# The first expert stage of a one-launch sandwich network: routing weights applied in front of the down projection, expert sums kept in one PSUM bank, and the dummy matmuls ahead of it made with real f32 weights

**Profile.** One profiled execution on the slowest core, in us unless ns is written; L12 is line 12 of the kernel. 1 busy time (PEld: TensorE's weight loads), 2 busy tenths in 40 slices (PEclk: granted clock), 3 DMA queues, 4 the chain that ended last, 5 costly groups with the idle time before them and its releaser, 6 DMA issues.

```text
span 326.0 us, 7822 instructions; the slowest of 8 cores (320.5 to 326.0 us)
## 1 busy us (share of the span) xinstructions
PE 280.8 (86%) x3182; PEld 189.7 (58%) x3182; DVE 183.4 (56%) x546; ACT 149.5 (46%) x270; POOL 23.8 (7%) x47
## 2 busy tenths in 40 slices
PE   2787977998888997999899989987989999987883
PEld 1445763654536555899565547554547777775352
DVE  4357796526356546121464464754746695884564
ACT  5336452564622463655324545523535684431360
POOL 4001120100000003200000010000021000010110
PEclk9999996999979999999999999999997599999998
DMA  7999999300000000000000000000000000000000
GB/s 186 303 334 334 328 334 349 135 2 0 2 2 0 2 2 1 3 0 2 0 0 2 2 2 2 0 4 2 1 1 4 2 2 2 2 4 2 1 2 16
DMA packets 2307, 19.33 MB, mean 59 GB/s; under 512 B 224, under 2 KB 864, under 8 KB 1376
## 3 DMA queue, kind: packets, MB, share of 16 engines
q1 hardware_dynamic: 2272, 18.84, 17.9%
HBM read 18.71 MB, written 0.13 MB: 58 GB/s over the span
## 4 chain that ended last, share of the span: by engine, by line
PE 66%; DVE 20%; ACT 6%; issue 5%; DMA 2%; DVEq 1%; SPq 0%; ACTq 0%
PE PS L324 9%; PE PS L1767 6%; PE PS L1788 5%; PE PS L1296 3%; PE PS L1215 3%; PE PS L1179 2%; PE PS L1306 2%; PE PS L2159 2%; PE PS L944 2%; PE PS L1272 2%; PE PS L945 2%; DMA masks<-in_masks 2%; PE PS L2127 2%; DVE turned L1410 1%; PE PS L2147 1%
## 5 line engine op out<-in xcount | busy, mean ns | idle before, releaser
L324 PE MATMUL PS<-masks 128*128 128x512 bf16 x186 | 52.4, 404 | 9.0 <-DMA masks<-in_masks 1.4
L182 ACT ACT_TABLE_LOAD x32 | 41.1, 1283 | 1.3 <-PEq L2900 0.7
L324 PEld LDWEIGHTS PS<-masks 128*128 128x128 bf16 x186 | 16.6, 103 | 35.1 <-issue 6.0
L1396 ACT ACTIVATE big<-PS 128x1536 f32<-128x1536 f32 (+2 forms) x15 | 17.6, 1194 | 21.4 <-PE PS L1296 21.4
L1215 PE MATMUL PS<-masks 128*128 128x256 bf16 (+1 forms) x104 | 19.6, 287 | 2.4 <-DVE qk L1414 1.5
L1410 DVE TENSOR_REDUCE turned<-PS 128x4 f32<-128x512 f32 (+1 forms) x16 | 14.6, 954 | 6.9 <-PE PS L1272 6.9
L1814 ACT ACTIVATE big<-PS,w_l_attend 128x256 f32<-128x256 f32 x32 | 13.6, 478 | 10.5 <-PE PS L1788 10.5
L1788 PE MATMUL PS<-UT,w_l_up 128*128 128x256 f32 x64 | 15.4, 384 | 0.4 <-ACT big L1814 0.4
L1767 PEld LDWEIGHTS PS<-w_l_down,big 128*128 128x128 f32 x128 | 15.3, 192 | 0.3
L1215 PEld LDWEIGHTS PS<-masks 128*128 128x128 bf16 x104 | 9.2, 97 | 10.8 <-issue 3.8
L1767 PE MATMUL PS<-w_l_down,big 128*128 128x128 f32 x128 | 15.4, 275 | 0.0
(11 more groups left out here) (408 smaller groups left out, 561.1 us busy)
## 6 DMA issues: line engine op xcount, KB each, us to landing
w_l_up<-in_l_up SPq DMA_DIRECT2D x2, 2048.0 KB, 32.9
w_l_down<-in_l_down SPq DMA_DIRECT2D x2, 2048.0 KB, 38.4
w_l_experts<-in_l_experts SPq DMA_DIRECT2D x1, 3038.0 KB, 14.5
w_l<-in_l SPq DMA_DIRECT2D x1, 2993.5 KB, 54.7
w_l_attend<-in_l_attend SPq DMA_DIRECT2D x1, 1724.0 KB, 22.1
w_l_mixer<-in_l_mixer SPq DMA_DIRECT2D x1, 913.0 KB, 46.2
w_l_mixer<-in_l_mixer SPq DMA_DIRECT2D x1, 689.0 KB, 16.2
masks<-in_masks SPq DMA_DIRECT2D x1, 272.0 KB, 5.1
```

The costliest lines, as they stand in the source:

```text
L182: act.preload_act_table(func)
L324: pe.matmul(self.PS[:, bank, :], self.ident_bf[:], self.masks[:, 0:512].bitcast(BF16), start=True, stop=True)
L1396: act.activation(ex[g % 2][:, :, c0:c1], PS[:, base:base + 4, c0:c1], ACT.Exp, scale=scale).then_inc(exp_ready, 1)
```

**Starting point.**

| what | value |
|---|---|
| time, median of 3 runs | 326.64 us (326.15 to 326.9) |
| the profiled execution | 327.8 us |
| its span on the slowest core (core 5) | 326.0 us |
| spans of the other cores | 320.5 to 324.2 us |
| mean granted TensorE clock, core 5 and core 3 | 0.966 and 0.987 |
| busy on core 5: TensorE, VectorE, ScalarE, POOL | 280.8, 183.4, 149.5, 23.8 us |
| the last chain, by engine | TensorE 66%, VectorE 20%, ScalarE 6% |

**Computes.**

```python
logits = xt @ gate_w.T
scores = softmax(logits)                                   # 8 experts
idx = top_k(scores + gate_b, 2)[1]
cw = sum(one_hot(idx, 8) * take(scores, idx)[..., None])   # [token, expert]
h1 = einsum('td,efd->etf', xt, w1) + b1
h3 = einsum('td,efd->etf', xt, w3) + b3                    # f has 256 columns
a = swiglu(h1 * h3)     # g = min(h[::2], 7); l = clip(h[1::2], -7, 7)
                        # g * sigmoid(1.702 g) * (l + 1)
y = einsum('etf,edf->etd', a, w2) + b2
routed = einsum('te,etd->td', cw, y)
shared = swiglu((xt @ sw1.T + sb1) * (xt @ sw3.T + sb3)) @ sw2.T + sb2
return routed + shared
```

**Change tried.**

- The shared expert comes first, then 0, 2, 4, 6, 1, 3, 5, 7.
- `choose` writes the routing weights to every 16th column of a zeroed 128-column tile (a 1.0 stands in column 8 for the shared expert), and all its steps come before VectorE's first product. The tile is transposed, and for each routed expert a matmul spreads its row over all 128 partitions (8 matmuls 128x256, in rounds of 3, 3 and 2). ScalarE copies them to SBUF.
- POOL multiplies the capped gate with the spread weights, ahead of its clamp.
- The biases and all nine down projections add up in PSUM bank 6. VectorE's additions to the SBUF sum are gone, and the norm behind reads the bank.
- The ring of up projections has 4 banks, each with both products of one half.
- The two products for the next mixer stand behind the last up projections.
- In the norm in front, each `keep_warm` matmul takes the f32 weights `L0a_fc` (128 by 256) in place of the bf16 pair.
- A memset of `neg` on POOL is repeated in a later stage.

```diff
-    def keep_warm(self, pe, count, bank=7):
+    def keep_warm(self, pe, count, bank=7, by=None):
         if "masks" in self.warm:
             for i in range(count):
-                pe.matmul(self.PS[:, bank, :], self.ident_bf[:], self.masks[:, 0:512].bitcast(BF16), start=True, stop=True)
+                if by is not None:
+                    pe.matmul(self.PS[:, bank, 0:by.shape[1]], by[:, 0:P], by, start=True, stop=True)
+                else:
+                    pe.matmul(self.PS[:, bank, :], self.ident_bf[:], self.masks[:, 0:512].bitcast(BF16), start=True, stop=True)
...
                 if not prepare:
-                    net.keep_warm(pe, WARM_STATS)
+                    net.keep_warm(pe, WARM_STATS, by=warm_by)
...
-                    net.keep_warm(pe, WARM_VAR)
+                    net.keep_warm(pe, WARM_VAR, by=warm_by)
...
-                    net.keep_warm(pe, WARM_ADDED if add_to is not None else WARM_SD)
+                    net.keep_warm(pe, WARM_ADDED if add_to is not None else WARM_SD, by=warm_by)
...
-    norm(net, net.X, "ln", T=net.UT, before=before, need=("l0_experts",), table=ACT.Exp)
-    n = E + 1
+    norm(net, net.X, "ln", T=net.UT, before=before, need=("l0_experts",), table=ACT.Exp, warm_by=w["L0a_fc"][:])
+    n, RING = E + 1, 4
+    order = (E, 0, 2, 4, 6, 1, 3, 5, 7)
+    ROUNDS = (order[1:4], order[4:7], order[7:9])
...
+            def down(i):
+                pe.wait_ge(a_ready, i + 1)
                 for t in range(NT):
-                    ins = pe.matmul(PS[:, 6 + e % 2, t * P:(t + 1) * P], act_out[e % 2][:, t * P:(t + 1) * P],
-                                    w["L0f_w2"][:, e, :], start=True, stop=True)
+                    ins = pe.matmul(PS[:, ACC, t * P:(t + 1) * P], act_out[i % 2][:, t * P:(t + 1) * P], w["L0f_w2"][:, order[i], :],
+                                    start=False, stop=i == n - 1, skip_group_check=True)
                 ins.then_inc(y_ready, 1)
...
+            def spread_weights(r):
+                if r:
+                    pe.wait_ge(spread_taken, 2 * r)
+                for x, bank in zip(ROUNDS[r], SPREAD):
+                    rows, at = slice(x // 2 * 32, x // 2 * 32 + 32), x * P // E
+                    ins = pe.matmul(PS[:, bank, 0:TOK], bc(w["ident"][rows, at:at + 1], [32, P]), weights[rows, :], start=True, stop=True,
+                                    skip_group_check=True)
+                ins.then_inc(spread, 1)
...
+            for i in range(2, n):
+                ups(i)
+                if i == 2:
+                    pe.wait_ge(weights_taken, 1)
+                    for t in range(NT):
+                        pe.matmul(PS[:, ACC, t * P:(t + 1) * P], weights[:, t * P:(t + 1) * P], w["L0f_b2"][:], start=t == 0, stop=False,
+                                  skip_group_check=True)
+                if i - 2 < len(ROUNDS):
+                    spread_weights(i - 2)
+                if i == n - 1:
                     pe.wait_ge(net.landed["l1_mixer"], 16)
-                    pe.matmul(PS[:, 6, 0:w["g_up"].shape[1]], w["g_downT"], w["g_up"], start=True, stop=True).then_inc(joined_w, 1)
...
+                    pe.wait_ge(spread_taken, 2 * len(ROUNDS))
+                    pe.matmul(PS[:, JOINED, 0:w["g_up"].shape[1]], w["g_downT"], w["g_up"], start=True, stop=True).then_inc(joined_w, 1)
+                down(i - 2)
+            pe.wait_ge(placed_w, 2)
+            pe.wait_ge(*net.scaled_centre_ready)
+            pe.matmul(PS[:, CENTRED, 0:w["g_wqkv"].shape[1]], net.scaled_centre[:], w["g_wqkv"], start=True, stop=True).then_inc(centred_w, 1)
             down(n - 2)
             down(n - 1)
...
+                    pool.tensor_tensor(weighed[i % 2], gated[i % 2], spread_w[:, i - 1, :], ALU.mult).then_inc(weighed_ready, 1)
+                pool.wait_ge(prod_ready, 2 * i + 2)
+                pool.tensor_scalar(prod[1][i % 2], prod[1][i % 2], 7.0, -7.0, ALU.min, ALU.max).then_inc(lin_ready, 1)
...
-            def add(e):
-                dve.wait_ge(y_ready, e + 1)
-                dve.wait_ge(acc_ready, e + 1)
-                for t in range(NT):
-                    ins = dve.scalar_tensor_tensor(out=net.acc[:, t, :], in0=PS[:, 6 + e % 2, t * P:(t + 1) * P],
-                                                   scalar=net.cw[:, t, e:e + 1], in1=net.acc[:, t, :],
-                                                   op0=ALU.mult, op1=ALU.add)
-                ins.then_inc(acc_ready, 1)
...
+            for i in range(n):
+                product(i, 0)
+                if 0 < i < n - 1:
+                    open_gate(i - 1)
+                    gate(i)
+                    activate(i - 1)
+                    product(i, 1)
...
-    return last_norm(net.acc, "ln", add_to=net.X)
+    return last_norm(total.rearrange("p (t d) -> p t d", t=NT), "ln", add_to=net.X)
```

More of the change, by code:

```diff
@@ L349, in _ @@
             pool.memset(net.turned[:], 0.0).then_inc(cleared, 1)
-            pool.memset(net.neg[1][:], 0.0)
+            pool.memset(net.neg[1][:], 0.0).then_inc(cleared, 1)
             pool.wait_ge(net.landed["first"], 16)
@@ L354, in _ @@
             net.diagonals_ready = (diagonals, 2)
-            pool.wait_ge(cleared, 3)
+            pool.wait_ge(cleared, 4)
             pool.memset(net.kpad[:, :, :, HD:HD + 1], 1.0).then_inc(cleared, 1)
-            net.ends["pool"] = (cleared, 3)
+            pool.memset(net.cw_rows[:, :, HD:HD + 1], 1.0).then_inc(cleared, 1)
+            net.ends["pool"] = (cleared, 6)
             pool.wait_ge(net.landed["l1_mixer"], 16)
@@ L369, in _, with norm @@
             load_table(net, act, ACT.Sqrt)
-def norm(net, src, kind, tok=None, T=None, scale=None, bias=None, add_to=None, before=(), need=(), table=None, recentre=None, prepare=(), mean=False):
-    norms(net, [*before, (src, kind, tok, T, scale, bias, add_to)], need, table, recentre, prepare, mean)
+def norm(net, src, kind, tok=None, T=None, scale=None, bias=None, add_to=None, before=(), need=(), table=None, recentre=None, prepare=(), mean=False,
+         warm_by=None):
+    norms(net, [*before, (src, kind, tok, T, scale, bias, add_to)], need, table, recentre, prepare, mean, warm_by)
 def last_norm(src, kind, add_to):
@@ L397, in aggregate, with norms @@
     return last
-def norms(net, steps, need=(), table=None, recentre=None, prepare=(), mean=False):
+def norms(net, steps, need=(), table=None, recentre=None, prepare=(), mean=False, warm_by=None):
     PS = net.PS
@@ L907, in l0_experts @@
     w, PS, big = net.w, net.PS, net.big
-    norm(net, net.X, "ln", T=net.UT, before=before, need=("l0_experts",), table=ACT.Exp)
-    n = E + 1
+    norm(net, net.X, "ln", T=net.UT, before=before, need=("l0_experts",), table=ACT.Exp, warm_by=w["L0a_fc"][:])
+    n, RING = E + 1, 4
+    order = (E, 0, 2, 4, 6, 1, 3, 5, 7)
+    ROUNDS = (order[1:4], order[4:7], order[7:9])
+    ACC, TURN, SPREAD = 6, 7, (7, 4, 5)
+    JOINED, CENTRED = 4, 5
     h1 = [big[:, i, 0:TOK] for i in range(2)]
+    weighed = [big[:, i, TOK:2 * TOK] for i in range(2)]
     prod = [[big[:, 2 + half, j * TOK:(j + 1) * TOK] for j in range(2)] for half in range(2)]
@@ L913, in l0_experts @@
     act_out = [big[:, 6 + i, 0:TOK] for i in range(2)]
[L914 to L917, removed]
+    weights, spread_w = net.RT, net.qk
+    total = PS[:, ACC, 0:TOK]
+    with net.stage("l0exp", "up h1_ready prod_ready gate_ready weighed_ready sig_ready lin_ready a_ready y_ready logits_ready centred exp_ready "
+                   "weights_ready turned weights_taken spread spread_taken opened dve_chain joined_w placed_w centred_w taken_w") as (
+            block, up, h1_ready, prod_ready, gate_ready, weighed_ready, sig_ready, lin_ready, a_ready, y_ready, logits_ready, centred, exp_ready,
+            weights_ready, turned, weights_taken, spread, spread_taken, opened, dve_chain, joined_w, placed_w, centred_w, taken_w):
         @block.tensor
@@ L920, in _, with ups @@
             net.after(pe, "pe")
[L921 to L928, removed]
+            gate_logits(net, pe, TURN, w["L0f_gate"][:], False, logits_ready)
+            def ups(i):
+                for half in range(2):
+                    u = 2 * i + half
+                    if u >= RING:
+                        pe.wait_ge(prod_ready, u - RING + 1)
+                    pe.matmul(PS[:, u % RING, 0:TOK], w["L0f_w1"][:, order[i], half, :], net.UT[:], start=True, stop=True, skip_group_check=True)
+                    pe.matmul(PS[:, u % RING, TOK:2 * TOK], w["L0f_w3"][:, order[i], half, :], net.UT[:], start=True, stop=True,
+                              skip_group_check=True).then_inc(up, 1)
@@ L932, in down @@
                 ins.then_inc(y_ready, 1)
[L934 to L946, removed]
-                    pe.wait_ge(net.landed["l1_mixer"], 16)
-                    pe.matmul(PS[:, 6, 0:w["g_up"].shape[1]], w["g_downT"], w["g_up"], start=True, stop=True).then_inc(joined_w, 1)
[L949 to L958, removed]
@@ new lines, in spread_weights @@
```

(145 more changed lines are left out.)

**After the run.** Run time went down by 1.0%.

| what | before | after |
|---|---|---|
| time, median of 9 runs each, taken in turn | 326.81 us (325.5 to 328.32) | 323.99 us (321.88 to 326.98) |
| ratio, 95% interval | | 0.9896 (0.9863 to 0.9930) |
| span of the slowest core, profiled execution | 326.0 us | 320.3 us |
| median of the eight spans | 323.05 us | 318.85 us |
| mean granted clock, lowest and highest core | 0.966 and 0.987 | 0.984 and 0.999 |

The change made the kernel faster by 1.0%, between 0.7 and 1.4%.

What follows compares the result with a forecast made beforehand. VectorE was taken to bound the stage's steady part. The stage's 4 to 4.5 us, less the loss in the norm in front, left 1.5 us; the clock added 1.2 us: 323.9 us, between 321.0 and 327.2 us.

Steps and rivals of the forecast that it cites:

- The steady part: Steady experts of the stage: VectorE bounds them at about 2.57 us each; without its 0.52 us addition, 2.3 to 2.4 us.
- POOL's second operation: Expert stage: a second POOL operation shaped like the 0.40 us clamp fits, though both slow VectorE a little.
- The spreading matmuls: First rounds of the expert stage: 8 new matmuls on TensorE at 0.43 us each cost 3.4 us.
- The stop ahead of the third expert: Expert stage: the third expert no longer waits for the next mixer's two products, a gain of about 2.4 us.
- The stage in sum: Whole expert stage, without the norm in front: 4 to 4.5 us shorter.
- the last addition: End of the expert stage: the last addition to the SBUF sum leaves it, a gain of 0.6 us.
- The dummies: Norm ahead of the stage: 15 f32 dummies take 6.4 us, so TensorE reaches the transposes some 2.8 us late.
- The clock: Behind the stage: if the clock stays up, up to 2.5 us gained; even chances, so 1.2 us counted.
- The time: Whole kernel: 323.9 us, between 321.0 and 327.2 us; faster by over 0.2% given 0.76.

**Why the prediction was right, and where it was off.**

**The main cause.** The kernel is faster because the expert stage itself became 5.0 us shorter (32.0 to 27.0 us from the transposes to the finished sum), and a full clock behind it gave 1.5 us more. The f32 dummies in front cost 2.9 us of that again. The largest single part of the stage's 5.0 us is VectorE's additions, which the sum in PSUM does away with: with them put back alone, for seven of the nine experts, the stage took 29.3 us, 2.3 us more, at 2.64 us an expert in place of 2.18. The two products for the next mixer, moved to the end of the stage, are at least 1.2 us of them, and the clock 0.4 us. The 1.1 us that are left, if these parts add up, were not isolated.

**The steady part.** The prediction said that VectorE bounds it, 2.57 us an expert with 0.52 us of additions on the chain, and that 2.3 to 2.4 us would be left. It came to 2.18 us: the bound passed over to TensorE, busy 8.00 of 8 us, whose four up projections and one down projection are 2.17 us. POOL's second operation took 0.78 us on average, more than its clamp (0.41), and at times drew out a VectorE product to 0.93 us, but VectorE had the room. The mechanism was right and the forecast gain a little low.

**The spreading matmuls.** The prediction charged 8 matmuls at 0.43 us to TensorE, one after the other, 3.4 us. The chain shows 0.64 us for three of them, 0.64 for the next three and 0.63 for the last two, 1.9 us: each record lasts 0.37 to 0.48 us, but those of a round read different groups of 32 rows, start within 0.3 us and run side by side. With the slower down projection behind each round (0.64 in place of 0.45 us), the three experts with a round take about 0.83 us more than the steady 2.18, 2.5 us together. This term was oversized by 0.9 us.

**The stop ahead of the third expert.** The prediction put it at 2.4 us and laid it to the two products for the next mixer. Putting these back in TensorE's queue cost 1.2 us. The old chain shows what else was in the stop: 1.0 us in which the second product waited for ScalarE, which copied the first one only behind a copy of h1 and a sigmoid, and 0.64 us of the weighted biases, which have only moved behind the third expert's up projections. The routing weights also come earlier, from 6.0 to 4.1 us after the transposes. No run isolates these parts.

**The stage in sum.** 4 to 4.5 us were forecast and 4.98 measured, 0.4 of that from the clock. But the terms that the prediction names don't come to its sum. Nine experts at 0.17 to 0.27 us each are 1.5 to 2.4 us; with 2.4 us for the stop and 0.6 us for the last addition that is 4.5 to 5.4 us, and less the 3.4 us of spreading it is 1.1 to 2.0 us. So the sum came near in part by luck. By place, in medians of the eight cores, 3.1 us were won ahead of the third expert (8.16 to 5.08 us behind the transposes). Nothing was won from there to the ninth expert (16.21 and 16.18 us), where the spreading and the biases spend what the shorter experts bring. The end of the stage won 1.9 us (7.63 to 5.76 us), 0.4 of it from the clock.

**The dummies.** The step that the f32 dummies are a plain delay of 2.8 us is confirmed: 2.93 us in the traces of all eight cores. Two runs show that they bring nothing here. With bf16 dummies the changed kernel got the 2.93 us in front back, kept its full clock and took 321.7 us against 324.0 (the intervals of the two ratios overlap); with f32 dummies alone the kernel before took 331.0 us against 326.5, and lost its clock as before.

**The clock.** The prediction gave even chances that the clock stays up behind the stage, and 2.5 us for it, so 1.2 us. It stayed up on all eight cores, and in the traces it is worth 1.9 us: that is what the stage, the norm behind it and the first projections fell by together (0.40, 1.32 and 0.19 us) in the kernel before, once 11 dummies filled TensorE's gaps at the end of the old stage. Of the time, that kernel won only 0.9 us (ratio 0.9972, up to 1.0000). Ahead of the fall TensorE had been busy 0.54 of 2 us, and in the changed kernel it is busy 1.67 of 2 us at that place. The Trainium skill, "TensorE: Matmul & The Clock Gate", section "What's actually happening", has it that "the default state is throttled, and activity releases the throttle"; the trace agrees, with 0.50 (1.2 GHz) behind the idle end and 1.00 (2.4 GHz) behind the filled one.

**The time.** 323.9 us were forecast and 323.99 measured. The nearness owes much to luck. With 1.1 to 2.0 us for the stage, the prediction's own terms give 326.2 to 327.1 us. And the terms by the traces are +2.9, -5.0, -1.3 and -0.2, 3.55 us in all, and what the slowest core makes of that varies with later falls of its clock.

**What to carry to other kernels.**

Before dummy matmuls are made heavier, count them between two waits: they run in order with the real work, and here 15 of them took 6.7 us where VectorE needed 3.8. When one engine's work is taken off the chain, price what the next engine needs, as the gain ends there (here TensorE's 2.17 us an expert). And independent work that has to be done anyway is worth most where the queue would idle at the end of a stage: two small products, 1.25 us in all, moved there, cut a gap of 1.73 us to 0.25, and with it left open the clock fell on five of eight cores.

**What the runs showed of the hardware that was not expected.**

- A gap of 1.73 us on TensorE was followed by a clock of 0.50 on five of eight cores and by 1.00 on three, in one program and one execution. With gaps of 0.64 and 0.42 us it fell on one of eight, and with one of 0.25 us on none.
- A clock kept up in one place did not pay in full: 1.9 us won in three stretches were 0.9 us of time, and three cores showed a new fall at about 290 us. The median core's span in the timed runs fell by 1.3 us (321.95 to 320.65).
- Three spreading matmuls of 32 rows by 256 columns in f32, each on its own 32 rows of the array, take 0.64 us in the chain, where three of 128 rows take 1.30 us. The view of the tile in the changed kernel (duration in ns, lowest, median and highest, then first and last start in us) shows the six records of one round overlap:

```profile
L956 PE MATMUL PS<-RT,w_first x6: 374/426/478, 30.7 to 31.0; 32*128 32x256 f32 x6
```
